# A chain of four graph layers: the second convolution without its node pass, relational stages with one complete inner state, and constant rows added by one product

### What does this kernel compute?

```python
def gcn_conv(x, src, dst, W, b, n):              # layer 0: twice, relu between
    msg = (x @ W)[src] * (dinv[src] * dinv[dst])[:, None]
    return segment_sum(msg, dst, n) + b
# layer 1: attention over the edges of a target
out = segment_sum(msg * mean_attn[:, None], dst, num_nodes) + bias
out = (out - mu) * rsqrt(var + LN_EPS) * ln_g + ln_b
return relu(out)
# layer 2: rgcn_conv, batch norm and relu, rgcn_conv
def rgcn_conv(x, edge_index, edge_type, W, root, bias):
    ...
    return einsum('nrd,rdo->no', mean, W) + x @ root + bias
# layer 3: attention again
z = segment_sum(alpha[:, None] * h_src, dst, N)
# between the layers
x = x + layer0(h);  x = x + layer1(h);  x = x + layer2(h);  x = x + layer3(h)
```

### Which lines change?

- A constant row used to be added to a PSUM tile by three products of one contracted row each (the row cut into three bf16 parts); now the parts lie on partitions 0, 32 and 64 and one product adds them.
- The second convolution no longer loads `x`, adds the row and stores `x_kept`. The second relational stage loads `x` itself and adds the row in the PSUM tile of its inactive product.
- The weighted sum adds bias and `ln_b` on TensorE (identity product plus row), reads mean and squares from PSUM, sums the squares with ScalarE's accumulator, and gives each step a lag of its own.
- The first relational stage stores `sum2a` with the root term already in it, and no `zd`; `zs` is scaled by 0 or 1 as it leaves PSUM. The second stage drops the loads of `zd` and `sum2a`, one VectorE addition and the store of `z3d`.

```diff
...
-ADD_B_ATT, ADD_INACTIVE, ADD_INACTIVE_X2 = range(3)
+ADD_B_ATT, ADD_INACTIVE, ADD_INACTIVE_X2, ADD_BIAS_L1, ADD_LN_B = range(5)
...
 
-        ones = sb("ones", [1, P], BF16)
-        row_parts = sb("row_parts", [1, 3, 3, D], BF16)
-        row_rest = sb("row_rest", [1, D])
+        LANES = (0, 32, 64)
+        ones = sb("ones", [LANES[2] + 1, P], BF16)
+        row_parts = sb("row_parts", [LANES[2] + 1, 5, D], BF16)
+        row_cut = sb("row_cut", [P, D], BF16)
+        row_rest = sb("row_rest", [P, D])
...
         def cut_row(dve, st, which, of):
-            st.link(dve.tensor_copy(row_rest[:, :], row[0:1, of, :]))
-            for part in range(3):
-                st.link(dve.tensor_copy(row_parts[:, which, part, :], row_rest[:, :]))
+            st.link(dve.tensor_copy(row_rest[:, :], row[:, of, :]))
+            for part, lane in enumerate(LANES):
+                st.link(dve.tensor_copy(row_cut[:, :], row_rest[:, :]))
+                st.link(dve.tensor_copy(row_parts[lane:lane + 1, which, :], row_cut[lane:lane + 1, :]))
                 if part < 2:
-                    st.link(dve.tensor_tensor(row_rest[:, :], row_rest[:, :], row_parts[:, which, part, :],
-                                              ALU.subtract))
-
-        def add_row(to, which):
-
-            for part in range(3):
-                last = nc.tensor.matmul(to.rearrange("p (t d) -> p t d", d=D), ones[:, :],
-                                        row_parts[:, which, part, None, :].broadcast_to([1, T, D]),
-                                        start=False, stop=part == 2, skip_group_check=True)
-            return last
+                    st.link(dve.tensor_tensor(row_rest[:, :], row_rest[:, :], row_cut[:, :], ALU.subtract))
+
+        def add_row(to, which, first=False):
+
+            return nc.tensor.matmul(to.rearrange("p (t d) -> p t d", d=D), ones[:, :],
+                                    row_parts[:, which, None, :].broadcast_to([LANES[2] + 1, T, D]),
+                                    start=first, stop=not first, skip_group_check=True)
...
+                    st.link(dve.memset(row_parts[:, :, :], 0.0))
...
+                    cut_row(dve, st, ADD_BIAS_L1, BIAS_L1)
+                    cut_row(dve, st, ADD_LN_B, LN_B)
...
-                    nx = two("nx", [P, TN * D])
-                    ny = two("ny", [P, TN, D])
-                    o_ps = [ps(f"{tag}_o_ps{k}", [P, TN * D], ctx) for k in range(2)]
...
-
-                            free(sp, n_made, c)
-                            sp.dma_start(nx[c.k][0:parts(c), :].rearrange("p (t d) -> p t d", d=D),
-                                         nodes_of(A["x"], c)).then_inc(nx_in[c.k], 16)
...
                             if not (isinstance(c.index, int) and c.index + 2 >= CH):
                                 fetch(at(c.half + 1, c.k))
-                            ready(sp, ny_ready, c)
-                            sp.dma_start(nodes_of(x_kept, c), ny[c.k][0:parts(c), :, :]).then_inc(ny_out[c.k], 16)
                             ready(sp, u_ready, c)
                             sp.dma_start(edge_cols(rows(h1), c), h_next[c.k][:, :, :]).then_inc(u_out[c.k], 16)
...
-                        else:
-                            ready(act, n_made, c)
-                            free(act, ny_out, c, 16)
-                            nc.scalar.activation(ny[c.k][:, :, :], o_ps[c.k][:, :].rearrange("p (t d) -> p t d", d=D),
-                                                 ACT.Copy).then_inc(ny_ready[c.k], 1)
...
-                        if not first:
-
-                            ready(pe, nx_in, c, 16)
-                            free(pe, ny_ready, c)
-                            for half in range(2):
-                                part = slice(half * T * D, (half + 1) * T * D)
-                                nc.tensor.matmul(o_ps[c.k][:, part], ident[:, :], nx[c.k][:, part],
-                                                 start=True, stop=False, skip_group_check=True)
-                                last = add_row(o_ps[c.k][:, part], ADD_INACTIVE)
-                            last.then_inc(n_made[c.k], 1)
...
                     if stats:
-                        st.link(dve.tensor_tensor(pair[:, 0:D], lead[:, :], extra[:, :], ALU.add))
+                        st.link(dve.tensor_copy(pair[:, 0:D], lead[:, :]))
...
+                def part(f, half, k, lag):
+
+                    if not isinstance(half, int) or 0 <= 2 * half + k - lag < CH:
+                        f(at(half, k - lag))
+
+                def lagged(eng, turn, most, st=None):
+
+                    pairs = CH // 2
+                    for i in range(4):
+                        turn(i // 2, i % 2)
+                    n = st.n if st else 0
+                    turn(2, 0)
+                    turn(2, 1)
+                    per = st.n - n if st else 0
+                    with eng.Fori(3, pairs) as i:
+                        if st:
+                            st.repeat(i, 3, per)
+                        turn(i, 0)
+                        turn(i, 1)
+                    if st:
+                        st.repeated(pairs - 3, per)
+                    for i in range(2 * pairs, CH + most):
+                        turn(i // 2, i % 2)
 
...
                     def early(c):
                         ready(sp, s_ready, c)
                         sp.dma_start(edge_cols(rows(raw1), c), s[c.k][:, :, :]).then_inc(s_out[c.k], 16)
-                        free(sp, y_ready, c)
+
+                    def fetch(c):
                         sp.dma_start(base[c.k][:, :, :], edge_cols(rows(x1d), c)).then_inc(base_in[c.k], 16)
-                        if not (isinstance(c.index, int) and c.index == 0):
-                            store(prev(c))
-
-                    def store(c):
+
+                    def late(c):
                         ready(sp, y_ready, c)
                         sp.dma_start(edge_cols(rows(x2), c), full[c.k][:, :, :]).then_inc(y_out[c.k], 16)
-                    streamed(sp, CH, loads, early, lambda c: None)
...
+                @block.tensor
+                def _(pe):
+                    def biased(c):
+                        ready(pe, s_ready, c)
+                        free(pe, normed, c)
+                        nc.tensor.matmul(y_ps[c.k][:, :], ident[:, :], s[c.k][:, :, :].rearrange("p t d -> p (t d)"),
+                                         start=True, stop=False, skip_group_check=True)
+                        add_row(y_ps[c.k][:, :], ADD_BIAS_L1).then_inc(y_made[c.k], 1)
+
+                    def shifted(c):
+                        ready(pe, g_ready, c)
+                        free(pe, y_ready, c)
+                        nc.tensor.matmul(v_ps[c.k][:, :], ident[:, :], n[c.k][:, :, :].rearrange("p t d -> p (t d)"),
+                                         start=True, stop=False, skip_group_check=True)
+                        add_row(v_ps[c.k][:, :], ADD_LN_B).then_inc(v_made[c.k], 1)
+
+                    def turn(half, k):
+                        part(shifted, half, k, 3)
+                        part(biased, half, k, 0)
+                    lagged(pe, turn, 3)
 
                 @block.scalar
                 def _(act):
-                    def scale(c):
-
+                    def spread(c):
+                        ready(act, meant, c)
+                        for t in range(T):
+                            last = nc.scalar.activation(sq[:, t, :], y_ps[c.k][:, t * D:(t + 1) * D], ACT.Square,
+                                                        bias=minus[c.k][:, t:t + 1], accum_out=var[c.k][:, t:t + 1])
+                        last.then_inc(summed[c.k], 1)
+                        ready(act, summed, c)
+                        nc.scalar.activation(sd[c.k][:, :], var[c.k][:, :], ACT.Sqrt, bias=eps[:, :],
+                                             scale=1.0 / D).then_inc(rooted[c.k], 1)
+
+                    def norm(c):
                         ready(act, inverted, c)
+                        free(act, v_made, c)
                         for t in range(T):
-                            last = nc.scalar.activation(y[c.k][:, t, :], y[c.k][:, t, :], ACT.Copy,
-                                                        scale=mean[c.k][:, t:t + 1])
-                        last.then_inc(scaled[c.k], 1)
-
-                    def norm(c):
-                        if not (isinstance(c.index, int) and c.index == 0):
-                            scale(prev(c))
-                        squares(act, y[c.k][:, :, :], sq[c.k][:, :, :], centred, squared, c)
-                        deviation(act, var[c.k][:, :], sd[c.k][:, :], summed, rooted, c)
-                    each_chunk(act, CH, norm)
-                    scale(at(CH // 2, 0))
+                            last = nc.scalar.activation(n[c.k][:, t, :], y_ps[c.k][:, t * D:(t + 1) * D], ACT.Identity,
+                                                        bias=shift[c.k][:, t:t + 1], scale=inv[c.k][:, t:t + 1])
```

(149 more changed lines are left out.)

5 lines of the change are left out of this document (removed).

### Where does the old version spend its time?

The page is one execution under the profiler, slowest core; times in us unless marked ns, Lnnn a source line. Parts: engine busy times, 40 slices in busy tenths (PEclk is TensorE's granted clock), DMA queues, the critical chain, the costliest instruction groups (busy, mean ns, idle before and its releaser), DMA issues. The chain is left out here.

```text
span 6240.7 us, 83465 instructions
## 1 busy us (share of the span) xinstructions
PE 3717.4 (60%) x20547; PEld 2945.3 (47%) x20547; DVE 4685.7 (75%) x9952; ACT 2019.1 (32%) x4524; POOL 3195.2 (51%) x3171
## 2 busy tenths in 40 slices
PE   6415445555665499996000588887788874545443
PEld 3202223232222299996000476775788873444442
DVE  9868867885676577776888688886567767888886
ACT  0013323442233244342233233342233323444443
POOL 7524447776666455550000444442555537777775
PEclk8756665555566598786555699998677776665665
DMA  2126643336999554440333566663999974343342
GB/s 54 37 70 185 190 147 92 101 102 116 160 165 162 121 96 88 85 91 21 99 108 110 96 123 126 129 122 89 206 246 240 243 206 115 104 111 108 107 113 63
DMA packets 518233, 771.74 MB, mean 124 GB/s; under 512 B 191131, under 2 KB 210053, under 8 KB 518150
## 3 DMA queue, kind: packets, MB, share of 16 engines
q1 hardware_dynamic: 412430, 670.05, 31.6%
q0 software_dynamic: 101024, 99.79, 21.1%
q10 hardware_dynamic: 4696, 1.07, 0.1%
HBM read 426.51 MB, written 348.28 MB: 124 GB/s over the span
## 5 line engine op out<-in xcount | busy, mean ns | idle before, releaser
L811 POOL DMA_INDIRECT ra_g<-x,last_i x392 | 374.8, 956 | 413.8 <-DVEq L2383 304.0
L811 POOL DMA_INDIRECT rb_g<-sum2a,last_i x392 | 409.1, 1044 | 329.4 <-DVEq L2383 204.2
L811 POOL DMA_INDIRECT a_g<-h,last_i x392 | 385.8, 984 | 307.0 <-DVEq L1847 196.5
L1888 PE MATMUL rb_m_ps<-wrel,rb_by_rel 128*128 128x64 f32 x3136 | 479.6, 330 | 77.8 <-DVEq L2400 77.8
L1888 PEld LDWEIGHTS rb_m_ps<-wrel,rb_by_rel 128*128 128x128 f32 x3136 | 474.1, 245 | 85.8 <-DVEq L2400 85.8
L811 POOL DMA_INDIRECT cb_g<-sum0a,last_i x392 | 400.2, 1021 | 213.6 <-issue 119.0
L811 POOL DMA_INDIRECT ca_g<-x_info,src_i x392 | 387.4, 988 | 159.7 <-issue 119.8
L822 POOL DMA_INDIRECT out<-a_y,out_i x392 | 394.7, 1007 | 139.8 <-issue 118.2
L811 POOL DMA_INDIRECT a_g<-sum2b,last_i x392 | 400.8, 1022 | 119.4 <-issue 119.4
L1888 PE MATMUL a_m_ps<-wrel,a_by_rel 128*128 128x64 f32 x3136 | 425.1, 305 | 0.0
L1888 PEld LDWEIGHTS a_m_ps<-wrel,a_by_rel 128*128 128x128 f32 x3136 | 419.6, 221 | 0.0
(11 more groups left out here) (620 smaller groups left out, 10560.0 us busy)
## 6 DMA issues: line engine op xcount, KB each, us to landing
x_info<-nf_x SPq DMA_DIRECT2D x48, 528.0 KB
z_nodes<-nf_z SPq DMA_DIRECT2D x49, 512.0 KB, 3.0
rb_nz<-z_nodes SPq DMA_DIRECT2D x49, 512.0 KB, 12.3
nf_x<-in_x SPq DMA_DIRECT2D x48, 512.0 KB
cb_nx<-in_x SPq DMA_DIRECT2D x48, 512.0 KB
x_kept<-cb_ny SPq DMA_DIRECT2D x48, 512.0 KB
rb_nx<-x_kept SPq DMA_DIRECT2D x48, 512.0 KB, 9.9
out<-rb_ny SPq DMA_DIRECT2D x48, 512.0 KB, 8.3
```

Source lines behind the costliest of these rows:

```text
L811: return pool.indirect_dma_start(out=tile, out_offset=None, in_=dram_t, in_offset=bass.IndirectOffsetOnAxis(ap=idx, axis=0))
L1888: last = nc.tensor.matmul(m_ps[:, t * D:(t + 1) * D], by_rel[:, rr, t * P:(t + 1) * P], wrel[:, which, rr, :], start=(rr == 0), stop=(rr = ...
```

### How long did it take before?

| pass | stretch | TensorE | VectorE | ScalarE | GpSimd | granted clock | DMA share | GB/s |
|---|---|---|---|---|---|---|---|---|
| second convolution (cb) | 1462 to 2112 | 394.6 | 442.3 | 199.8 | 399.1 | 0.62 | 0.87 | 157 |
| weighted sum of layer 1 (w) | 2960 to 3462 | 1.0 | 415.7 | 145.7 | 2.0 | 0.50 | 0.32 | 102 |
| first relational stage (ra) | 3462 to 4345 | 734.6 | 692.7 | 317.9 | 378.9 | 0.87 | 0.61 | 117 |
| second relational stage (rb) | 4345 to 5135 | 648.4 | 533.1 | 246.3 | 409.1 | 0.75 | 0.91 | 227 |
| layer 3 | 5135 to 6240 | 505.1 | 855.7 | 435.0 | 803.5 | 0.61 | 0.39 | 102 |

### Did it help?

The edit saved 4.0% of the run time.

The change took the median from 6210.1 to 5968.2 us, a ratio of 0.9599 (95% interval 0.956 to 0.9638). The forecast was 5920 us, from 5855 to 5990. The profiled execution of the changed kernel has a span of 5962.5 us.

The account below looks back on a forecast made before the run. Three passes, each bound by something else: GpSimd's gathers in the second convolution, VectorE in the weighted sum, VectorE's order in the second relational stage. -95 -110 -80 +5 -10 = -290 us, predicted 5920 us, 5855 to 5990 in 8 of 10 cases.

Parts of the forecast that it names:

- the three terms: Forecast gains of the three main passes: second convolution 95 us, weighted sum 110 us, second relational stage 80 us.
- Second convolution: Second convolution: without load, products and store, GpSimd's 10.6 us a chunk sets the step, from 12.6 us; 95 us less.
- Weighted sum: Weighted sum: VectorE bounds it and loses four passes near 0.69 us each; step from 9.57 to 7.3 us, 110 us less.
- a loop of square, root, inverse and scaling: Weighted sum: ScalarE's squares and eight scalings, about 2.0 us, form a loop with root and inverse; step taken as 7.3 us.
- Second relational stage: Second relational stage: VectorE's order is the chain; a 33 us addition and most waits for data and types go; 80 us less.
- The small terms: First relational stage 5 us more, from eight scaled ScalarE copies for one; shorter row products elsewhere 10 us less.
- The 10 us for single row products: Passes outside the main terms: shorter row products save 10 us.
- The way to the other side: ScalarE loops in weighted sum (+21) and first relational stage (+69), gathers hold two passes: about 6297 us; slower by over 1%: 0.01.

### Why was the prediction right, and in which terms it was not?

The kernel became 242 us faster where 290 us were forecast. The main cause is three passes that step faster from chunk to chunk: the weighted sum (98 us with its longer drain), the second convolution (82 to 89 us with the gap behind it) and the second relational stage (56 us). Behind the second is the traffic of the node streams: with these streams alone put back, the pass took 582 us instead of 519. Each of the three terms was forecast too large, by about 10, 12 and 24 us.

**Second convolution, 95 us forecast, 82 to 89 measured: size near, reason wrong.** The prediction compared with the sister pass that has no node stream (10.5 us a chunk) and with GpSimd's own time, 10.6 us, and that was sound: the pass now steps every 10.88 us, GpSimd idles only for its own issue, and 401 + 129 us of gathers fill it. The number came from this comparison and did not depend on the reason. The reason was ScalarE's wait of 242 us for the store of `x_kept`. That wait was a symptom. With the node streams alone put back, on constant tiles and with no computing engine waiting for them, the pass took 582 us instead of 519; with the load, products and copy and no store 543 us; with everything, ScalarE's wait of 205 us included, 585 us. Without the coupling the traffic shows as gathered rows that land late (VectorE waited 77 us for them, 42 to 46 us in the changed kernel) and as a late edge store (26 us). With the coupling, and in the kernel before, it shows mostly as a wait for ScalarE: VectorE waited 57 and 76 us for ScalarE's squares and only 51 and 56 us for gathered rows. The pass is as long either way. Load and store were not put back singly. The queues of the pass before the change and after it show what left (packets, MB, share of the 16 engines' time):

```profile
q0 software_dynamic: 12112, 12.41, 50.9%
q1 hardware_dynamic: 32562, 83.19, 38.3%
```

```profile
q0 software_dynamic: 12267, 12.59, 47.4%
q1 hardware_dynamic: 19440, 35.40, 19.3%
```

48 MB went, and in these two traces the gathers' 12.5 MB hold the engines half the time.

**Weighted sum, 110 us forecast, 98 measured: step right, loop another one, drain left out.** The step was forecast at 7.3 us, without a sum that gives it, so part of its fit is luck; it is 7.36 us (before 9.57). The old weighted sum in the new kernel took 460 us against 355.5. The prediction named a loop of square, root, inverse and scaling. By the timeline a loop between ScalarE and VectorE does set the new step, and no longer the sum of VectorE's passes, but it goes another way: eight scalings on ScalarE (2.5 us, forecast at 2.0), the gain (0.7), the chunk's multiply and running sum (3.5), reciprocal and shift. The squares and the root run beside the running sum and end almost 2 us before it. VectorE waits 1.1 us a chunk in the loop. That the number of VectorE passes is not the limit was tested: one more pass of 0.68 us a chunk, laid beside ScalarE's scalings, changed the time from 355.5 to 356.1 us. Not in the sum was the deeper pipeline: the drain behind the pass, whose steps now lag up to three chunks, is 8 us longer, and with the old weighted sum put back it was short again.

**Second relational stage, 80 us forecast, 56 measured: this step failed.** The prediction said that VectorE's own order is the chain, so that the addition (33 us) counts in full and the waits for data on top. With the addition alone put back the pass took 665 us, within the 650 to 669 us of the untouched pass and 7 to 15 us above two on the same chip: at most half of the 33 us shows. With the three streams alone put back it took 704 us, with both 690 us. The streams were the cause that could be shown, 33 to 47 us of the 56; the rest was put back by neither and stays open. The mistake was to add terms that take each other's place. Before, the DMA engines were 95% busy in the pass at 235 GB/s; when 37 MB went, VectorE waited less for data, and waits for others stayed or came out: 82 us for ScalarE's turned copy still, and 14 us newly for the copy of the products. TensorE is busy 593 to 609 us in a pass of 657 to 669, the DMA engines 91 to 94% of it. That a chain of one engine is not the bound beside neighbours as full as that fits all these runs; which neighbour bounds the pass now was not tested.

**The small terms.** The first relational stage cost 5.5 us (5 forecast); in a second pair of traces, of both kernels on another chip, it was 3 us faster, so no more than its scatter. The 10 us for single row products in the first convolution and layer 3 did not come (+1.3 and -0.8 us); that the TensorE time saved there was off the path is argued from this alone. The setup grew by 7 us, which the prediction had not counted. The trace places it in the cutting of the rows: from a start at 396 us the last of 15 row parts is written at 416.2 us, where the last of 9 was written at 409.2 us. No run left this out.

**The way to the other side** did not come about. It had ScalarE's accumulating squares make a step of 10.0 us in the weighted sum; the step is 7.36 us, and the squares lie beside the running sum. It had the gathers hold the two other passes where they were: GpSimd's gathers do set the second convolution's step now, but at 10.88 us and not at the 12.6 us before, since the node streams that made it longer are gone.

### To carry to other kernels

- A long in-order wait in the profile may name a victim and not the cause. Put the suspected stream back without its waits, and the work without its stream, before you credit the wait: here 205 us of waiting added 4 us to the 63 us of the bare streams.
- Where DMA engines are 90% busy, measure what a removed stream is worth by putting it back, and count a removed operation as nothing until the next full engine is named. Terms of such a sum replace each other. The busy share does not show the relief: it went from 95% to 94% while the pass became 56 us shorter.
- Passes of one code scatter more than the totals tell. Compare pass by pass, on one chip, and take unchanged passes as the measure of the noise: here 19 us in one pass of 657 and 40 us in another of 690.

### What did the hardware show that was not expected?

- A byte that is gathered in rows of 256 bytes held the DMA engines 4 to 7 times as long as a byte of the plain streams: in the changed second convolution 12.6 MB took 47.4% of the 16 engines' time over 520 us (313 us of one engine for a MB), 35.4 MB of plain transfers took 19.3% (45 us for a MB); on another chip it was 28.9% and 20.9% over 517 us (191 and 48). Both traces are of the same kernel, and the pass took 522 and 518 us, so the time that gathers hold the engines is not the time that they need. The Trainium skill, in "DMA: Bandwidth & Descriptors" under Specifications, puts the least transfer for line rate at 512 B. These traces agree in direction, 191 to 313 us a MB against 45 to 48, though no run varied the row size and the two kinds of transfer differ in more than that.
- The layer 1 scores, the same code in all ten traces, took from 674 to 714 us. TensorE was busy 645 us of 760 at a mean granted clock of 0.88 in the shortest and 702 us of 760 at 0.83 in the longest. That is nearly as much as a whole part of this change, and it fell to either side: the pass was 22 us longer in the kernel before in the first pair of traces, and 20 us longer in the changed one in the second pair.
- ScalarE's squares with a sum took no longer than plain scalings of the same size: an ACTIVATION_READ_ACCUMULATOR of 0.27 us follows each square of 128x64, but overlaps the next one, so that eight take 2.5 us in all, like the eight scalings.
